# Moving the position-bias work behind the first key maxima and query products of a one-core transformer block

### What is the reference?

```python
emb = layernorm(x) + ctx                     # per batch: 256 x 128
q, k, v = emb @ wq + bq, emb @ wk + bk, emb @ wv + bv
w  = pos_bias * (abs(t - j) < 32)            # 256 x 256, the same for all batches
ek = exp(k - max_t(k));  ew = exp(w - max_row(w))
num, den = ew @ (ek * v), ew @ ek            # the "aft" products
attn = (sigmoid(q) * num / den) @ wo + bo
a  = layernorm(attn + emb) * gamma + beta
x  = x + tanh(g_xattn) * layernorm2(relu(a @ w1 + b1) @ w2 + b2 + a)
xf = layernorm(x)
p  = top-2 softmax of xf @ gate_w.T          # 8 experts
x  = x + tanh(g_ffn) * sum_e p[e] * ((silu(xf @ w1_e) * (xf @ w2_e)) @ w3_e)
```

### What does the change do?

In the list of steps, the key maximum of batch 0 and the query products of batches 0 and 1 come in front of "exp"; the "keys and values" of batch 1 and the key maximum of batch 1 follow without the statistics of batch 2 between them; the statistics of batch 2 come behind the "ekv" product and the transposes of batch 0; "ew" comes behind those as well. Three small constants of VectorE leave "exp" for a step of their own ahead of the keys and values. The weighing and the adding of an expert become two steps that follow each other; only the last expert, which is handled in two parts, gets another order by it (both multiplies, then both additions). All other numbers are shifted, and their order is as before.

```diff
 STEP_AT = {                                   # numbers give the order
-    "x stats": (0, 1, 8, 20),
+    "x stats": (0, 1, 17, 21),
...
-    "keys and values": (7, 9, 29, 31),
-    "key maximum": (11, 15, 37, 38),
-    "query": (13, 18, 46, 47),
-    "ek and ekv transposed": (14, 32, 48, 49),
-    "emb + bo": (16, 35, 36, 54),
-    "ekv": (19, 25, 44, 45),
-    "aft": (22, 41, 62, 65),
+    "keys and values": (8, 9, 30, 32),
+    "key maximum": (10, 14, 38, 39),
+    "query": (11, 12, 47, 48),
+    "ekv": (15, 26, 45, 46),
+    "ek and ekv transposed": (16, 33, 49, 50),
+    "emb + bo": (19, 36, 37, 55),
+    "aft": (23, 42, 63, 66),
...
-WEIGHTS_AT = {"band": 4, "exp": 10, "ew": 12, "gate low": 60, "order": 61, "rank": 153, "owners": 177}
+WEIGHTS_AT = {"band": 4, "constants": 7, "exp": 13, "ew": 18, "gate low": 61, "order": 62, "rank": 154, "owners": 182}
-HI_AT = [17, 24, 39, 40, 42, 55, 66, 89]
+HI_AT = [20, 25, 40, 41, 43, 56, 67, 90]
...
-SUM_AT = [163, 167, 168, 176, 271, 279, 285, 286]
+SUM_AT = [165, 170, 172, 181, 277, 286, 293, 295]
+WEIGHED_AT = [164, 169, 171, 180, 276, 285, 292, 294]
...
-            def add_expert(v):
-
-                e = v
+            def weigh_expert(e):
+
                 dve.wait_ge(p_back[e // 2], 32)
-                for i, cut in enumerate(parts(ECH * v + ECH - 1)):
-                    dve.wait_ge(y_ready, ECH * (v + 1) + i)
-                    dve.tensor_tensor(pall[:, e, cut], pall[:, e, cut], y_bank(v, i)[:, cut],
+                for i, cut in enumerate(parts(ECH * e + ECH - 1)):
+                    dve.wait_ge(y_ready, ECH * (e + 1) + i)
+                    dve.tensor_tensor(pall[:, e, cut], pall[:, e, cut], y_bank(e, i)[:, cut],
                                       ALU.mult).then_inc(yp_done, 1)
-                    if e == 0:
-                        dve.wait_ge(x1T_done, DENSE)
-                    dve.wait_ge(yp_done, v + 1 + i)
-                    if v:
-                        dve.wait_ge(acc_done, v)
+
+            def add_expert(e):
+
+                if e == 0:
+                    dve.wait_ge(x1T_done, DENSE)
+                else:
+                    dve.wait_ge(acc_done, e)
+                for i, cut in enumerate(parts(ECH * e + ECH - 1)):
+                    dve.wait_ge(yp_done, e + 1 + i)
                     dve.tensor_tensor(acc[:, cut], acc[:, cut], pall[:, e, cut], ALU.add).then_inc(acc_done, 1)
...
                     dve.wait_ge(band_step, TPB)
                     dve.tensor_scalar(wneg[:, :], wmax[:, :], -1.0, None, ALU.mult).then_inc(band_step, 1)
+                if step == "constants":
                     dve.wait_ge(ld_cols, 16)
                     dve.tensor_scalar(negbq[:, :], cols[:, C_BQ:C_BQ + 1], -1.0, None, ALU.mult).then_inc(consts_done, 1)
```

More of the change, by code:

```diff
@@ L67 @@
 STEP_AT = {
-    "x stats": (0, 1, 8, 20),
-    "emb transposed": (2, 3, 26, 27),
-    "emb": (5, 6, 21, 23),
-    "keys and values": (7, 9, 29, 31),
-    "key maximum": (11, 15, 37, 38),
-    "query": (13, 18, 46, 47),
-    "ek and ekv transposed": (14, 32, 48, 49),
-    "emb + bo": (16, 35, 36, 54),
-    "ekv": (19, 25, 44, 45),
-    "aft": (22, 41, 62, 65),
[L78 to L95, removed]
@@ L96 @@
-    "top 2": (126, 135),
-    "route": (127, 138),
-    "probs transposed": (148,),
-}
-WEIGHTS_AT = {"band": 4, "exp": 10, "ew": 12, "gate low": 60, "order": 61, "rank": 153, "owners": 177}
-HI_AT = [17, 24, 39, 40, 42, 55, 66, 89]
[L104 to L107, removed]
@@ L116 @@
-BLOCK_OUT_AT = [195, 202, 206, 216, 223, 228, 235, 241, 246, 250, 255, 259, 267, 269, 272]
-ROWS_AT = [281]
+    "x stats": (0, 1, 17, 21),
+    "emb transposed": (2, 3, 27, 28),
+    "emb": (5, 6, 22, 24),
+    "keys and values": (8, 9, 30, 32),
[5 more added lines that the diff above has]
+    "aft": (23, 42, 63, 66),
+    "xf again": (31, 133, 134, 135),
+    "attention": (34, 58, 77, 84),
@@ new lines @@
+    "y": (35, 53, 71, 75),
+    "z1 stats": (44, 60, 82, 86),
+    "x + beta": (51, 52, 54, 76),
+    "n1": (59, 65, 83, 88),
+    "a": (64, 68, 87, 92),
+    "feed forward 0": (69, 74, 93, 95),
+    "a + b2": (70, 72, 91, 106),
+    "feed forward 1": (78, 79, 96, 97),
+    "feed forward 2": (85, 89, 104, 110),
+    "z2 stats": (94, 99, 109, 115),
+    "z2 times gamma": (98, 101, 111, 119),
+    "x1": (100, 102, 114, 121),
+    "xf": (103, 105, 117, 123),
+    "xf transposed": (107, 108, 126, 130),
@@ new lines @@
+    "xf low": (112, 113, 143, 208),
+    "scores": (120, 137),
+    "top 2": (127, 136),
+    "route": (128, 139),
+    "probs transposed": (149,),
+}
+WEIGHTS_AT = {"band": 4, "constants": 7, "exp": 13, "ew": 18, "gate low": 61, "order": 62, "rank": 154, "owners": 182}
+HI_AT = [20, 25, 40, 41, 43, 56, 67, 90]
+LO_AT = [29, 57, 73, 80, 81, 150, 176, 177]
+IN_AT = [118, 124, 125, 148, 151, 160, 161, 162, 166, 167, 185, 282, 283, 284, 291, 296]
+HID_AT = [116, 122, 131, 152, 155, 156, 158, 163, 174, 186, 187, 279, 280, 281, 287, 289]
@@ new lines @@
+OUT_AT = [129, 132, 157, 159, 168, 178, 179, 183, 184, 189, 275, 290, 297, 298, 299, 300]
+SUM_AT = [165, 170, 172, 181, 277, 286, 293, 295]
+WEIGHED_AT = [164, 169, 171, 180, 276, 285, 292, 294]
+SPREAD_AT = [138, 140, 141, 142, 144, 145, 146, 147]
+LOAD_AT = [153, 173, 175, 215, 216, 218, 234, 241]
+BACK_AT = [201, 202, 204, 214, 225, 226, 227, 231, 250, 268, 269, 270, 271, 301, 302]
+CHUNK_AT = [188, 190, 195, 213, 229, 236, 245, 257]
+BLOCK_IN_AT = [191, 192, 197, 205, 209, 219, 223, 232, 237, 243, 247, 252, 258, 262, 265]
@@ L118 @@
+BLOCK_HID_AT = [193, 194, 198, 203, 210, 217, 222, 230, 238, 242, 248, 253, 256, 261, 266]
+BLOCK_T_AT = [196, 199, 206, 212, 220, 224, 235, 239, 244, 249, 254, 259, 263, 267, 273]
+BLOCK_OUT_AT = [200, 207, 211, 221, 228, 233, 240, 246, 251, 255, 260, 264, 272, 274, 278]
+ROWS_AT = [288]
 HID_SLOTS = 4
@@ L130, in steps @@
     for name, ats in (("weights high", HI_AT), ("weights low", LO_AT), ("unit in", IN_AT), ("hidden", HID_AT),
-                      ("unit out", OUT_AT), ("expert sum", SUM_AT), ("spread", SPREAD_AT), ("load", LOAD_AT), ("chunk", CHUNK_AT),
+                      ("unit out", OUT_AT), ("expert weighed", WEIGHED_AT), ("expert sum", SUM_AT), ("spread", SPREAD_AT), ("load", LOAD_AT), ("chunk", CHUNK_AT),
                       ("block in", BLOCK_IN_AT), ("block hidden", BLOCK_HID_AT), ("block transposed", BLOCK_T_AT),
@@ L781, in _ @@
                     hidden(i)
+                if step == "expert weighed":
+                    weigh_expert(i)
                 if step == "expert sum":
```

### Where does the old version spend its time?

One profiled execution on the slowest core, in us unless ns is written; L12 is line 12 of the kernel. 1 busy time (PEld: TensorE's weight loads), 2 busy tenths in 40 slices (PEclk: granted clock), 3 DMA queues, 4 the chain that ended last, 5 costly groups with the idle time before them and its releaser, 6 DMA issues.

```text
span 119.6 us, 2016 instructions
## 1 busy us (share of the span) xinstructions
PE 106.6 (89%) x580; PEld 83.5 (70%) x580; DVE 82.6 (69%) x272; ACT 64.4 (54%) x158; POOL 49.7 (42%) x64
## 2 busy tenths in 40 slices
PE   5675979799999999999999997689999999799970
PEld 5562759698999689986758841357888887587650
DVE  0879998969955957998986769965245434226982
ACT  0246756888877789458614230327688777342300
POOL 1446240959542332420007778700666666720000
PEclk9999999999999999999999999999999999999999
DMA  3889999000000000000009981670011111114022
GB/s 103 257 243 326 360 421 456 0 0 8 0 0 0 0 5 0 0 0 3 0 28 224 259 335 47 157 177 0 22 49 44 44 44 47 49 44 142 33 88 90
DMA packets 7595, 12.28 MB, mean 103 GB/s; under 512 B 1432, under 2 KB 4888, under 8 KB 7568
## 3 DMA queue, kind: packets, MB, share of 16 engines
q1 hardware_dynamic: 5984, 10.14, 25.8%
q0 software_dynamic: 736, 1.52, 3.7%
q10 hardware_dynamic: 864, 0.49, 1.5%
HBM read 10.09 MB, written 3.05 MB: 110 GB/s over the span
## 4 chain that ended last, share of the span: by engine, by line
PE 63%; DMA 8%; issue 7%; ACT 6%; POOL 5%; DVE 4%; SPq 3%; POOLq 1%; DVEq 0%
PE bank L1051 6%; PE bank L1065 6%; PE bank L1167 6%; DMA ex<-experts_in 5%; PE bank L1205 5%; PE bank L976 5%; PE bank L978 4%; PE bank L977 4%; POOL xg_dram L444 4%; DMA cx<-ctx_in 3%; PE bank L1143 3%; PE bank L1154 3%; PE bank L1145 3%; PE bank L1144 3%; PE bank L1019 3%
## 5 line engine op out<-in xcount | busy, mean ns | idle before, releaser
L419 POOL TENSOR_TENSOR rstd<-ve,mhalf 128x2 f32<-128x2 f32 x16 | 11.3, 703 | 25.5 <-DVE ve L513 25.4
L912 ACT ACTIVATE hid<-bank 128x512 f32<-128x512 f32 (+1 forms) x17 | 9.6, 572 | 19.5 <-PE bank L978 15.5
L1205 PE MATMUL bank<-hid,ex 128*128 128x512 f32 (+1 forms) x36 | 15.5, 552 | 1.6 <-DVE hid L709 1.6
L709 DVE TENSOR_TENSOR hid<-hid,bank 128x512 f32<-128x512 f32 (+1 forms) x17 | 10.9, 652 | 7.0 <-PE bank L978 6.6
L976 PE MATMUL bank<-xfT_hi,ex_hi 128*128 128x512 f32 x32 | 13.8, 432 | 1.0 <-ACT ys L903 0.7
L693 DVE TENSOR_TENSOR bhid<-bhid,bank 128x256 f32<-128x256 f32 x15 | 6.3, 422 | 10.1 <-ACT bhid L890 9.2
L444 POOL DMA_INDIRECT xg_dram<-xfs,pos_id x8 | 8.1, 1009 | 11.7 <-DVE pos_id L670 9.6
L978 PE MATMUL bank<-xfT_hi,ex_lo 128*128 128x512 f32 x32 | 12.6, 394 | 0.0
L977 PE MATMUL bank<-xfT_lo,ex_hi 128*128 128x512 f32 x32 | 12.6, 393 | 0.0
L450 POOL DMA_INDIRECT y_dram<-kv,hr x8 | 7.7, 961 | 11.0 <-ACT kv L903 11.0
L425 POOL TENSOR_TENSOR ex_lo<-ex,ex_hi 128x512 fp32r<-128x512 f32 x8 | 10.1, 1283 | 1.9 <-ACT ex_hi L808 1.9
(11 more groups left out here) (146 smaller groups left out, 250.5 us busy)
## 6 DMA issues: line engine op xcount, KB each, us to landing
ex<-experts_in SPq DMA_DIRECT2D x4, 768.0 KB, 8.5
pall<-p_dram SPq DMA_DIRECT2D x8, 256.0 KB, 5.7
xg_dram<-blank_in SPq DMA_DIRECT2D x1, 975.0 KB, 12.2
hr<-xg_dram SPq DMA_DIRECT2D x7, 130.0 KB, 2.6
x<-x_in SPq DMA_DIRECT2D x4, 128.0 KB, 2.9
cx<-ctx_in SPq DMA_DIRECT2D x4, 128.0 KB, 3.5
w<-w_in SPq DMA_DIRECT2D x2, 256.0 KB, 3.5
yg<-y_dram SPq DMA_DIRECT2D x1, 512.0 KB, 3.1
```

The lines of the kernel that those rows point to most:

```text
L419: pool.tensor_tensor(rstd[:, norm, tok(b)], ve[:, norm, tok(b)], mhalf[:, :], ALU.pow).then_inc(rstd_done[norm], 1)
L709: dve.tensor_tensor(hid[:, u % HID_SLOTS, cut], hid[:, u % HID_SLOTS, cut], bank[H2_BANK[u % 2]][:, cut], ALU.mult).then_inc(hid_done, 1)
L1205: mm = pe.matmul(y_bank(v, i)[:, tokens], ex[:, v, cut], hid[:, u % HID_SLOTS, tokens], start=(c == 0), stop=(c == ECH - 1))
```

### How long did it take before?

| | |
|---|---|
| median of 3 runs | 121.35 us (121.08 to 121.58) |
| profiled execution, its own time | 121.36 us |
| its span in the trace | 119.6 us |
| TensorE (PE) busy | 106.6 us, 89% |
| VectorE (DVE) busy | 82.6 us, 69% |
| ScalarE (ACT) busy | 64.4 us, 54% |
| GpSimd (POOL) busy | 49.7 us, 42% |
| chain that ended last | PE 63%, DMA 8%, issue 7%, ACT 6%, POOL 5%, DVE 4% |

### What did the forecast say?

The prediction took the load of the first expert weights to hold the kernel where the change acts; 121.35 us less 0.1 on that path and 0.1 at the end gave 121.15 us, 8 in 10 between 120.55 and 121.75.

### What happened to the run time?

Run time went up by 0.81%.

The changed kernel is slower: a median of 123.17 us (22 executions, 121.51 to 125.91) against 121.46 us for the kernel before measured beside it (22 executions, 121.08 to 122.62); the ratio is 1.0081, interval 1.0054 to 1.0108. The ratio leaves out executions more than 1.5% above the quickest of their kernel; the medians count all.

A forecast was written before the change was run, and what follows sets the result against it.

The forecast's parts named there:

- What bounds the front: Early kernel: the load of the first expert weights, landing at 14.56 us, holds the path, not the moved steps.
- the price of the projections: Early TensorE products: four took 1.89 us to 9.38 us; two more, about 0.45 us each, end near 10.3 us.
- The sum: Whole kernel: 121.35 us less 0.1 on the early path and 0.1 at the end gives 121.15 us.
- How far the delay reaches: Position exponential 0.8 us later, near 10.65 us; aft products 0.5 late, near 13.7; batch 2 embedding copy near 15.9.
- The rival named for the other side: Position exponential's whole delay holds aft products until about 14.8 us, pushing batch 2 by 0.7: 122.0 us; slower 0.12.
- Gain on the path: Query exponential 1 leaves the path between two expert copies: up to 0.36 us, of which some 0.1 is left.
- the tail: Last expert: both multiplies before both additions, each pair overlapping, worth about 0.1 us on the last store.

The follow-up runs named there:

- the quick execution: The profiled execution of the changed kernel, nothing further altered, among the quickest of its 22: 121.52 us, with a span of 119.7 us.

### Why was the prediction wrong?

The main cause, outright: in some executions, and to judge by the times in most (18 of 22 above 122.4 us), TensorE runs many of its first projections (7.5 to 12 us) at the lower of its two clock levels, 1.2 instead of 2.4 GHz, and the new order puts the exponential of the position bias, and with it everything up to batch 2, behind those projections. With the clock low as the first projections begin in both, by leaving out the products of zeros at the kernel's start, the old order took 121.45 us and the new one 122.92 us, 1.47 us more. On the same chip, with 13 products of zeros instead of 8, which kept TensorE occupied up to the first transposes, the new order took 121.70 us (121.49 to 121.95 in ten of twelve executions), no different from the kernel before at 121.78 us beside it (ratio 0.9983, interval 0.9962 to 1.0004). The change as it stands took 123.17 us against 121.46.

- **What bounds the front: right where the clock is up, wrong otherwise.** The prediction said that the landing of the first expert weights holds the path and that the moved steps do not. In the quick execution that is so: the path runs through the load up to 15.02 us and on through the expert copies. In a slow execution of the changed kernel (126.10 us) the chain runs through the projections, the second query exponential, the position exponential, its transposes, the copies and the aft products, and the load does not occur in it.
- **The term that failed: the price of the projections.** The sum took 1.89 us for the eight pieces of four products, and two more products at about 0.45 us each, from a single execution, as if they were fixed, and so let the position exponential begin near 10.65 us. In the quick execution this held: twelve pieces took 2.75 us. Where part of them ran at the lower clock they took 3.76 to 4.44 us and ended near 11.5 to 12 us, not 10.3. The position exponential stands behind them twice in the new order, on ScalarE behind both query exponentials and on VectorE behind the key maximum of batch 0, and began at 11.95 to 12.43 us, not 10.65.
- **How far the delay reaches.** The prediction put it at 0.5 us for the aft products, most of it hidden behind the load. The quick execution agrees well (13.93 us, 13.7 foreseen), but with slow projections the aft products began at 15.16 to 15.64 us, which is past the load, and the embedding copy of batch 2 at 17.41 us in the kernel with no products of zeros. In the old order, with the eight pieces just as slow (3.29 us), the position exponential began at 9.79 us and the aft products at 13.49, since nothing of the projections stands ahead of that exponential. Slow projections are on the chain there too, through the key maximum of batch 1, but they moved the aft products by 0.27 us only (13.22 in the kernel before).
- **The rival named for the other side had the right place and the wrong reason.** It let the aft products begin near 14.8 us, past the load, and gave 122.0 us, from the whole delay of the position exponential and the order of two copies on ScalarE; these, at the full clock, left the aft products at 13.93 us and the time near 121.5 us. The lower clock was not thought of, although the products of zeros at the start and the idle time of TensorE behind them (1.2 us, from 5.0 to 6.3) stood in the trace.
- **Gain on the path, and the tail: right in direction.** The prediction took 0.1 us off the path to the embedding copy of batch 2 and 0.1 us off the end of the last expert. The query exponential between the two expert copies did go, and 0.27 us of its 0.36 was won in the quick execution, where 0.1 was foreseen. From the multiply of the expert before the last to the end of the last addition it takes 2.81 us (114.58 to 117.39), 2.99 before (114.31 to 117.30), 0.18 less; the split of weighing and adding alone gave a ratio of 1.0023, interval 0.9991 to 1.0055, so no gain that can be measured. In the quick execution a load that landed 0.46 us later took both back.
- **A second, rarer loss.** In an execution of 126.10 us the clock fell once more near 15 us, behind 2 us in which TensorE was busy for 0.64, and the aft products took 3.78 us instead of 1.99. The two executions of the first measurement near 125.9 us have the same mean granted clock, 0.959. With 13 products of zeros at the start the same happened in an execution of 123.82 us whose first projections had run at full rate. Products of zeros put into TensorE's later waits, ahead of the position transposes and the aft products, left the time at 123.27 us in four executions; in the one that was profiled the first projections were slow and there was no second fall. So the second fall is an addition in a few executions, and not what the others lose.

TensorE: Matmul & The Clock Gate of the Trainium skill (section "What's actually happening") states that half rate is the default and that activity lifts it, and that one and the same kernel meets another number of slow matmuls from run to run. The runs here agree: without products of zeros at the start the first pieces took 634 ns each and the later ones 379, and the twelve pieces of the changed kernel took 2.75 us in one execution and 4.44 us in another.

Not separated is how the 1.47 us divide among the moved steps: with the query products of batch 1 alone put back the kernel took 122.46 us, so a good part seems to hang on the key maximum and the query of batch 0. In that kernel's profile, with slow first pieces as well, the embedding copy of batch 2 began at 16.98 us, 0.43 us ahead of the 17.41 us of the new order without products of zeros. That the slow groups of the unmodified change (122.5 us and above) all come from slow first projections is inferred and not shown one by one: of its executions only one at 121.52 us and one at 126.10 us were profiled. The inference rests on the runs with more and with no products of zeros, and on the clock on record. Six of the eleven executions at 123.0 to 123.4 us have a mean granted clock of 0.981 or 0.982, about the 0.983 of the profiled execution with products of zeros in the later waits (123.38 us), whose low stretch lies at 8 to 12 us. Not run either was the old order with 13 products of zeros.

### What carries over to other kernels?

Work that is moved in front of a chain near the start of a kernel has to be priced at TensorE's lower clock as well, and so has what stands behind it on the engines that work in the order of the list; an order that keeps the chain free of early matmuls is worth keeping, even where a profile at the full clock shows slack. Where times come in groups, profile an execution of each group before explaining the mean, and look whether products that warm TensorE up reach to the first real ones without an idle gap, as 13 of them did here and 8 did not.

### What did the runs show of the hardware?

- The recorded granted clock can be 1.00 while TensorE runs at half rate: in the old order without products of zeros the page of the profile shows a clock of 1.0 throughout, but the first pieces took 634 ns each and the last of that line 379, and the eight took 3.29 us instead of 1.89. The durations of equal instructions tell it. The Trainium skill, in TensorE: Matmul & The Clock Gate (section "Seeing it yourself"), warns that the clock's trace events have been found unreliable; this trace agrees.
- Eight products of zeros at the start, 3.8 us of work followed by 1.2 us idle, did not make the clock sure. With them the first projections ran at full rate from start to end in two of six profiled executions; in two they began at 379 ns a piece and the granted clock fell to 0.50 a little after 8 us, recorded in the trace; in two the first pieces took 634 ns already, under a recorded clock of 1.00. They brought the old order nothing: without them it took 121.45 us, ratio 0.9968, interval 0.9936 to 1.0000.
- In the changed kernel, TensorE was busy for 0.64 and 0.83 us of the stretches 10 to 12 and 12 to 14 us in the quick execution and the clock stayed at 1.00; in the slow one it was busy for 0.64 us of 12 to 14 us and the clock fell to 0.50 by 16 us. The same list of steps can go either way.
